# Two-layer graph network: the stage between the layers moved into the first layer's walk

## The edit

A block whose last edge has been summed goes through the middle stage during the first layer. At items 0, 2 and 4 of each body a step handles one block, whose place is read from a table `block_i` that VectorE makes before the walk; a block may be handled more than once, the last time with its full sums, so there are 375 steps and two more behind the walk, against 98 blocks. On TensorE a step has the linear map of this block, then the transposition of the block before it, and then that one's map `w_up`. Each step stores 128 rows of `x1_table` and 128 rows of `up_table`. `agg` gets a margin of 128 columns, and a step sets the columns one block behind its own to zero. The second half of `agg` is set to zero by VectorE once the first table is stored, ahead of the first walk, and the plan and `block_i` are made behind that; ScalarE waits for `block_i` before it makes the first `picks`. The second layer's first ends and attributes are loaded ahead of the last steps, its first `edge_attr_8` behind the last store. The weights `w_out` are put together behind the second layer. In the walk the one-hot matrix of the next item is made behind the addition.

```diff
 # TensorE
+            def turn_rows(t):
+                after(pe, pe_turn, st_normed, t)
+                pe.wait_ge(h_copied, t)
+                nc.tensor.transpose(b_turned, h_st, ident[:, :]).then_inc(st_turned, 1)
+            def linear(t):
+                pe.wait_ge(x1_out, t)
+                pe.wait_ge(st_in, t + 1)
+                mm(b_lin, sums_st, w_t[:, :], start=True, stop=False)
+                mm(b_lin, ones[0:1, :], bias_row[0:1, :], start=False, stop=True).then_inc(lin_done, 1)
+            def table_rows(t):
+                pe.wait_ge(up_out, t)
+                pe.wait_ge(h_copied, t + 1)
+                mm(b_up, h_turn, w_up[:, :], start=True, stop=True).then_inc(up_done, 1)
...
+                                if j in STEPS:
+                                    t = (p * NBODY + n) * NST + STEPS.index(j)
+                                    linear(t)
+                                    turn_rows(t)
+                                    table_rows(t)
 # ScalarE
+            def up_rows(t):
+                after(act, act_turn, up_done, t + 1)
+                after(act, act_turn, up_stored, 16 * t)
+                copy(up_st, b_up, scale=INV_UP).then_inc(up_out, 1)
+            def step(t, at):
+                after(act, act_turn, lin_done, t)
+                copy(sums_st, agg[:, ds(at, P)]).then_inc(st_in, 1)
+                after(act, act_turn, st_var, t + 1)
+                nc.scalar.activation(deviations[:, 0:1], spread[:, 0:1], ACT.Sqrt).then_inc(st_sd, 1)
+                up_rows(t)
+                after(act, act_turn, st_scales, t + 1)
+                nc.scalar.activation(h_st, x1_st, ACT.Relu, bias=scales[:, 1, 0:1], scale=scales[:, 0, 0:1]
+                                     ).then_inc(st_normed, 1)
...
+                            if L.n == 0 and j in STEPS:
+                                seq = n * BODY + j
+                                after(act, act_turn, L.added, p * (NIT + 1) + seq + 2)
+                                at = act.value_load(block_i[0:1, ds(seq + 1, 1)], min_val=0, max_val=NODES - 2 * P)
+                                step((p * NBODY + n) * NST + STEPS.index(j), at)
 # VectorE
+            def copy_turned_rows(t):
+                dve.wait_ge(st_turned, t + 1)
+                dve.wait_ge(up_done, t)
+                v.tensor_copy(h_turn, b_turned).then_inc(h_copied, 1)
+            def step(t, at):
+                dve.wait_ge(lin_done, t + 1)
+                dve.wait_ge(x1_stored, 16 * t)
+                dve.wait_ge(st_normed, t)
+                v.tensor_tensor(x1_st, b_lin, arena[:, ds(at, P)], ALU.add).then_inc(x1_out, 1)
+                if not isinstance(at, int):
+                    v.tensor_copy(agg_all[:, ds(at, P)], zeros[:, :])
+                dve.wait_ge(x1_out, t + 1)
+                v.bn_stats(stats[:, 0, :], x1_st).then_inc(st_stats, 1)
...
+                v.tensor_scalar(spread[:, 0:1], moments[:, 0, 1:2], EPS, None, ALU.add).then_inc(st_var, 1)
+                copy_turned_rows(t)
+                dve.wait_ge(st_sd, t + 1)
+                v.reciprocal(scales[:, 0, 0:1], deviations[:, 0:1]).then_inc(st_inv, 1)
...
+                        add_sums(L, p, seq, j)
...
+                        make_hot(p, seq + 1, n + (j + 1) // BODY, (j + 1) % BODY)
+                        if j in STEPS:
+                            at = dve.value_load(block_i[0:1, ds(seq + 1, 1)], min_val=0, max_val=NODES - 2 * P)
+                            step((p * NBODY + n) * NST + STEPS.index(j), at)
...
+                    dve.wait_ge(table_ready, 1)
+                    v.memset(agg[:, NODES:2 * NODES], 0.0)
                 with dve.Fori(0, passes) as p:
+                    make_plan(L, p)
                     floats(L, p, 0)
+                    next_plan(L, p)
+                    if L.n == 0:
+                        make_blocks(L, p)
 # SyncE
+            done = passes * NBODY * NST
+            sp.sem_inc(layers[1].turned, 1)
+            load_edges(layers[1], 0, 0, feats=False)
+            store_x1(done, LAST * P)
...
+            store_up(done + 2, (LAST + 1) * P)
+            after(sp, sp_turn, x1_stored, 16 * (done + 2))
+            after(sp, sp_turn, up_stored, 16 * (done + 3))
             sp.sem_inc(table_ready, 1)
+            load_edges(layers[1], 0, 0, ends=False)
```

More of the change, by code:

```diff
@@ L53, in build_gnn @@
     PREPS = M + 1
+    STEPS = (0, 2, 4)
+    NST = len(STEPS)
+    LAST = NB - 2
     h0_table = nc.dram_tensor("h0_table", (NODES, P), f32, kind="Internal").ap()
@@ L66, in build_gnn @@
         arena = sb("arena", [P, NODES])
-        agg = sb("agg", [P, 2 * NODES])
+        agg_all = sb("agg", [P, P + 2 * NODES])
+        agg = agg_all[:, P:P + 2 * NODES]
         rows = sb("rows", [P, SLOTS, P])
@@ L87, in build_gnn @@
         base_neg = sb("base_neg", [1, NIT + 26])
+        block_i = sb("block_i", [1, NIT + 1], i32)
+        block_f = sb("block_f", [1, NIT + 1])
         small = sb("small", [P, 4])
@@ L146, in build_gnn @@
         b_mlp, b_turn = bank[6], bank[7]
+        sums_st, x1_st, h_st, h_turn, up_st = (scratch[:, P * i:P * (i + 1)] for i in range(5))
+        b_lin, b_turned, b_up = (bank[i][:, 0:P] for i in range(3))
         x_zeroed = sem("x_zeroed")
@@ L168, in build_gnn @@
         table_ready = sem("table_ready")
[L169 to L172, removed]
+        st_in = sem("st_in"); lin_done = sem("lin_done"); x1_out = sem("x1_out"); st_stats = sem("st_stats")
+        st_var = sem("st_var"); st_sd = sem("st_sd"); st_inv = sem("st_inv"); st_scales = sem("st_scales")
+        st_normed = sem("st_normed"); st_turned = sem("st_turned"); h_copied = sem("h_copied")
+        up_done = sem("up_done"); up_out = sem("up_out"); x1_stored = sem("x1_stored"); up_stored = sem("up_stored")
         fin_staged = sem("fin_staged"); fin_x = sem("fin_x"); fin_ready = sem("fin_ready")
@@ L185, in __init__ @@
                 self.plan_step = s("plan_step")
+                self.plan_next = s("plan_next")
+                self.blocks = s("blocks")
                 self.meta_in = s("meta_in")
+                self.ef_in = s("ef_in")
                 self.floats = s("floats")
@@ L257, in _, with load_edges @@
                          [(raw_ends[:, 0, :], src), (raw_ends[:, 1, :], dst), (raw_ea[0:MT], ea4)]]
-            def load_edges(L, prep, macro):
+            def load_edges(L, prep, macro, ends=True, feats=True):
                 after(sp, sp_turn, L.turned, L.rounds * prep + 1)
-                for to, of in edge_data[L.n]:
-                    sp.dma_start(to, tiles(of)[ds(MT * macro, MT), :]).then_inc(L.meta_in, 16)
-                if L.n == 1:
+                if ends:
+                    for to, of in edge_data[L.n]:
+                        sp.dma_start(to, tiles(of)[ds(MT * macro, MT), :]).then_inc(L.meta_in, 16)
+                if feats and L.n == 1:
                     items = ea8.rearrange("(i t b e) c -> i t b (e c)", b=16, e=8, t=G)
@@ L268, in load_edges @@
                             sp.dma_start(raw_ef[q:q + PAIRS * (IM - 1) + 1:PAIRS, :, k, :],
-                                         items[ds(IM * macro, IM), min(2 * q + k, G - 1), :, :]).then_inc(L.meta_in, 16)
+                                         items[ds(IM * macro, IM), min(2 * q + k, G - 1), :, :]).then_inc(L.ef_in, 16)
             def load_all_edges(L):
@@ L277, in load_all_edges @@
                     load_edges(L, L.preps_before(p) + PREPS, 0)
-                after(sp, sp_turn, L.meta_in, 16 * L.loads * (L.preps_before(passes) + 1))
+                after(sp, sp_turn, L.meta_in, 16 * 3 * (L.preps_before(passes) + 1))
+                if L.n == 1:
+                    after(sp, sp_turn, L.ef_in, 16 * 2 * PAIRS * (L.preps_before(passes) + 1))
             sp.sem_inc(layers[0].turned, 1)
@@ L293, in _ @@
             passes = sp.value_load(small_i[0:1, 0:1], min_val=1, max_val=PASSES)
[L294 to L302, removed]
@@ L303, in _, with store_x1, store_up, store_body @@
-            sp.wait_ge(x1_stored, 16 * NBG)
+            L = layers[0]
+            def store_x1(t, at):
+                after(sp, sp_turn, x1_out, t + 1)
+                sp.dma_start(x1_table[ds(at, P), :], x1_st).then_inc(x1_stored, 16)
+            def store_up(t, at):
+                after(sp, sp_turn, up_out, t + 1)
+                sp.dma_start(up_table[ds(at, P), :], up_st).then_inc(up_stored, 16)
+            def store_body(p, m, c):
+                n = m * CH + c
+                for q, j in enumerate(STEPS):
+                    t = (p * NBODY + n) * NST + q
+                    item = n * BODY + j
+                    block_at = lambda i: sp.value_load(block_i[0:1, ds(i, 1)], min_val=0, max_val=NODES - 2 * P)
+                    store_x1(t, block_at(item + 1))
+                    store_up(t, block_at(item if q == 0 else item - 1))
@@ new lines, in _ @@
+            with sp.Fori(0, passes) as p:
+                load_edges(L, L.preps_before(p) + 1, 1)
```

(191 more changed lines are left out.)

31 lines of the change are left out of this document (11 added, 20 removed).

## The computation

```python
h = maximum(layernorm(x), 0)
x = x + segment_sum(edge_weight[:, None] * h[src], dst) @ W.T + b        # first layer

h = maximum(layernorm(x), 0)                                             # second layer
s, v = h[:, :32] @ W_up_s / sqrt(32), (h[:, 32:] by threes) @ W_up_v / sqrt(32)
w = silu(silu(edge_attr_8 @ A1 + b1) @ A2 + b2) @ A3                     # weights of each edge
m = products of s[src], v[src], edge_attr_4 and w
x = x + segment_sum(m, dst) @ W_out / 10 / sqrt(64)
```

## Where the time went without the edit

| | |
|---|---|
| median of 3 runs | 8232.62 us (8232.42 to 8233.53) |
| profiled execution | 8235.03 us, span 8233.3 us |
| GpSimd busy | 5941.4 us (72%) |
| TensorE, VectorE, ScalarE busy | 5217.8 (63%), 3654.6 (44%), 2991.5 us (36%) |
| gathers of the first layer | 3125, 2956.0 us busy, 1020.7 us idle before them |
| gathers of the second layer | 3125, 2953.4 us busy, 1002.5 us idle before them |
| busy of 200 us, 2050 to 2250 (first layer) | GpSimd 151.24, TensorE 78.33, VectorE 46.79, ScalarE 7.25 |
| busy of 200 us, 6000 to 6200 (second layer) | GpSimd 151.24, TensorE 176.58, VectorE 137.64, ScalarE 142.99 |

### One profiled run, no edit

One profiled execution on the slowest core, in us unless ns is written; L12 is line 12 of the kernel. 1 busy time (PEld: TensorE's weight loads), 2 busy tenths in 40 slices (PEclk: granted clock), 3 DMA queues, 4 the chain that ended last, 5 costly groups with the idle time before them and its releaser, 6 DMA issues.

```text
span 8233.3 us, 137632 instructions
## 1 busy us (share of the span) xinstructions
PE 5217.8 (63%) x28267; PEld 4503.8 (55%) x28267; DVE 3654.6 (44%) x11935; ACT 2991.5 (36%) x9290; POOL 5941.4 (72%) x6273
## 2 busy tenths in 40 slices
PE   2433343343343343343678888888888888888887
PEld 2333333333333333333567777777777777777776
DVE  3222222222222222222346666666666666666664
ACT  2000000000000000000247676676676667667665
POOL 5777777777777777777337777777777777777773
PEclk9999999999999999999879999999999999999999
DMA  4222222222222222222122222222222222222223
GB/s 106 54 54 53 53 54 53 53 54 53 54 54 54 53 54 54 53 54 53 49 72 57 57 62 57 57 62 57 57 62 57 57 62 57 57 61 58 57 58 94
DMA packets 358741, 482.72 MB, mean 59 GB/s; under 512 B 171005, under 2 KB 252561, under 8 KB 358592
## 3 DMA queue, kind: packets, MB, share of 16 engines
q0 software_dynamic: 200000, 410.00, 19.0%
q1 hardware_dynamic: 157044, 70.83, 3.2%
q10 hardware_dynamic: 1676, 1.67, 0.1%
HBM read 456.42 MB, written 25.67 MB: 59 GB/s over the span
## 4 chain that ended last, share of the span: by engine, by line
POOL 43%; issue 30%; PE 14%; ACT 6%; DMA 2%; POOLq 2%; ACTq 2%; DVE 1%; SPq 0%; DVEq 0%
POOL rows L364 43%; PE bank L930 4%; ACT arena L373 3%; PE bank L868 3%; PE bank L879 2%; PE bank L862 2%; DMA rows<-up_table,picks 2%; ACT arena L447 1%; POOLq L218 1%; PE bank L843 1%; PE bank L855 1%; ACTq L373 1%; DMA out_dram<-arena 1%; ACT agg L392 1%; PE bank L969 0%
## 5 line engine op out<-in xcount | busy, mean ns | idle before, releaser
L364 POOL DMA_INDIRECT rows<-h_table,picks x3125 | 2956.0, 946 | 1020.7 <-issue 951.9
L364 POOL DMA_INDIRECT rows<-up_table,picks x3125 | 2953.4, 945 | 1002.5 <-issue 930.1
L918 PE MATMUL bank<-hot,rows 128*128 128x64 f32 x6250 | 1482.7, 424 | 2371.8 <-DMA rows<-h_table,picks 2371.8
L918 PEld LDWEIGHTS bank<-hot,rows 128*128 128x128 f32 x6250 | 1379.8, 329 | 2477.3 <-issue 1972.5
L373 ACT ACTIVATE arena<-rows,arena 128x128 f32<-128x128 f32 x6250 | 1784.9, 362 | 51.4 <-issue 18.4
L930 PEld LDWEIGHTS bank<-hot,scratch 128*128 128x128 f32 x12500 | 1624.2, 198 | 318.5 <-DVE scratch L722 187.0
L373 ACT ACTIVATE picks<-src_t 128x5 int32 (+1 forms) x1260 | 260.4, 207 | 4216.7 <-DMA rows<-h_table,picks 3649.8
L930 PE MATMUL bank<-hot,scratch 128*128 128x64 f32 x12500 | 1607.6, 277 | 118.4 <-DVE scratch L722 118.4
L668 DVE TENSOR_TENSOR agg<-bank,agg 128x64 f32 x626 | 140.6, 225 | 2852.0 <-PE bank L918 2851.2
L879 PE MATMUL bank<-a_pair,scratch 128*128 128x256 f32 (+1 forms) x3756 | 984.3, 372 | 0.0
L708 DVE TENSOR_REDUCE arena<-arena 128x64 f32<-128x192 f32 x1250 | 535.0, 428 | 804.4 <-ACT arena L373 789.8
(11 more groups left out here) (95 smaller groups left out, 1921.3 us busy)
## 6 DMA issues: line engine op xcount, KB each, us to landing
rows<-h_table,picks POOLq DMA_INDIRECT x3125, 2.5
rows<-up_table,picks POOLq DMA_INDIRECT x3125
arena<-in_edge_attr_dram SPq DMA_DIRECT2D x162, 100.0 KB
arena<-in_edge_attr_dram SPq DMA_DIRECT2D x27, 250.0 KB
h_table<-agg SPq DMA_DIRECT2D x14, 448.0 KB, 6.1
x_table<-arena SPq DMA_DIRECT2D x14, 448.0 KB, 3.0
up_table<-agg SPq DMA_DIRECT2D x14, 448.0 KB, 3.0
arena<-x_table SPq DMA_DIRECT2D x14, 448.0 KB, 3.9
```

Of the source, the lines that this page charges most:

```text
L364: pool.indirect_dma_start(out=rows[:, s, :], out_offset=None, in_=L.table[:, :], in_offset=bass.IndirectOffsetOnAxis(ap=picks[:, s:s + 1], ...
L918: last = mm(b_sums[j][:, 0:W], rows[:, G * j + t, :], hot[:, third, t, :], start=t == 0, stop=t == G - 1)
```

## Expected

GpSimd's gathers were taken to set both walks' pace, with the gap between them on the path; 8232.6 less 187 for the gap plus 18 at the start gave about 8064 us; predicted 8065, range 8040 to 8180.

## Measured

Change in run time: -2.2%.

The kernel takes 8050.43 us (median of 4 runs, 8049.61 to 8050.80) against 8232.52 us before (median of 4 runs): a ratio of 0.9779, 95% interval 0.9762 to 0.9796. The profiled execution took 8050.12 us, its span is 8048.3 us.

What follows compares the result with a forecast made beforehand.

Steps and rivals of the forecast that it cites:

- The walk keeps GpSimd's pace: First walk: it keeps GpSimd's pace, 31.3 us a body, only if three steps fit in that.
- The fit is narrow: Steps in the walk: 8 us apart, 10.4 with an item between, 29 us a body, so three fit narrowly in 31.3.
- The chance given to a slower kernel: First walk: costlier handovers make a body 34 us, 125 bodies add 340 us, 8400 us; slower had chance 0.16.
- What is left of the gap: Between the walks: last item, three steps, last block's transposition, map and store, 27 us to the last store's landing.
- 7 us more: Second layer's first feature load: its 9.11 us of issuing no longer delay the row numbers, a gain of 7 us.
- 187 forecast: Gap between the walks: feature load begins 180 us earlier, plus 7 us for row numbers no longer delayed.
- The start: Ahead of the first gather: VectorE's zeroing, 10.6 us, with plan, block table and picks behind it, about 18 us later.

## Looking back

### Why the prediction was right, and where it was off

The main cause of the gain is the gap between the two walks. GpSimd's gathers set the pace of both walks, and between them it gathered nothing for 226.9 us before the change and 31.2 after: -195.7 us of a span that fell by 185.0 (the medians fell by 182.1). The stage that filled the gap now runs inside the first walk, in 375 steps that each take one block through it, at three of the five items that make one body of the walk (31.3 us). The prediction named this gap as the thing that goes, and said that the middle stage would be paid for in a walk whose other engines wait.

- **The walk keeps GpSimd's pace.** Forecast, and so measured: 3903.4 us from first to last gather against 3907.0, with the 375 steps in it. A kernel with four steps a body took 8051.35 us, no more than the 8050.43 with three.
- **The fit is narrow: this step failed.** The prediction put consecutive steps 8 us apart, 10.4 where an item lies between, and 29 us of a body's 31.3. It counted three register loads in a step at up to 1.74 us each; a trace of before has no step to read them from. With a step at every item the distance was 6.0 us inside a body and 6.8 across its end, and the idle time at two of those loads was 0.85 and 0.53 us. With four steps a body the distance where an item lies between went down to 8.4 us. Even the kernel with five steps lost only 77.6 us (8128.04 us, one run), where one item in 25, which also prepares edge data, took 11.1 us. The chance given to a slower kernel rested on this estimate and was too high: four steps a body, 34.4 us by it (three times 8, and 10.4), cost nothing.
- **What is left of the gap.** Forecast: 27 us from the last gather to the last store's landing, where the load of the features begins. Measured: 24.0 us, 4004.83 to 4028.82. Forecast: 7 us more because issuing that load no longer delays the row numbers. Measured: from the load's first issue to the features' first transposition on TensorE 20.4 us before (4196.06 to 4216.42) and 10.4 after (4028.82 to 4039.25), 9.9 us less.
- **The features, not the first gather, set the second walk.** The prediction reckoned from the load of the features and not from the gap, and so did not count the whole 195.7: GpSimd then fills its row buffers and waits for products, 17.0 us in all instead of 13.0. Net of that 4.0 us the gap is worth 191.7 us, against 187 forecast. With the features loaded twice, one load behind the other, the first gather of layer two stayed, those waits grew by 9.5 us and the time by 10.3 us.
- **The start.** Forecast 18 us later, measured 19.5 (80.93 to 100.45 us); VectorE's zeroing of 12544 columns took 10.51 us, forecast 10.6. That these microseconds are on the path was shown by zeroing in 25 slices inside the walk: 8034.3 us by ScalarE and 8034.7 by VectorE, with the first gather at 84 us, 16 us earlier.
- **Not in the sum.** 12.8 us: the first walk 3.5 shorter, the second 4.5 shorter apart from those waits, and 4.7 behind the last gather. The gathers themselves were busy 3.7 and 4.5 us less in the two layers, which lies within what they differ by from one execution to the next. Of the 4.7, 1.7 are where the first output of the final stage comes 5.2 us behind the last sum instead of 6.9: TensorE starts there 0.3 us earlier, the plan for a further pass being no longer made, and in the 3.7 us ahead of that output its granted clock was 1.00, the higher of its levels (2.4 GHz), against 0.62 before. That part is luck: six further kernels, with the same final stage, had 0.50 to 0.74 there and took 5.9 to 7.0 us, and 97.9 to 100.8 us behind the last gather, against 96.7 after the change and 101.4 before. The other 3.0 were not traced to a cause. With these the forecast of 8065 us lay 15 us above the time, inside its range of 8040 to 8180.

### What to carry to other kernels

Where one engine sets the pace of two stages, look for the stretch between them in which it does nothing, and move that work under its pace; it is free as long as its serial chain, not its busy time, fits between two of the pacing engine's items, and buffers even out a long item. Read a chain's length from a run in which it is saturated, and at every kind of place: here 6.0 us inside a body, 6.8 across its end, and 11.1 at the item with more to do, for which five steps left no room. Then see what the second stage waits for next, which need not be its first instruction, and look for long zeroings by VectorE beside GpSimd's gathers: one of 10.5 us held them up, 25 short copies of zeros did not.

### What the hardware showed unexpectedly

A single VectorE zeroing of 12544 columns, 10.51 us by its row, held one of GpSimd's indirect gathers for 11.21 us, where others took 0.94; with 25 copies of zeros of 0.68 us each in its place the mean gather stayed at 945 ns, and none beside a copy took over 0.95. The zeroing may have begun before its row does: VectorE's instruction ahead of it ended at 84.03 us and the zeroing at 97.10, 13.07 us later, and two gathers in that time, at 84.16 and 85.60 us, were not held. Before the change the reverse can be seen: while GpSimd zeroed for 7.57 us, VectorE's copy of 32 x 32 took 7.38 us, and 0.17 us in the kernel after, where GpSimd zeroes nothing there.

```profile
3994.91 7.57 POOL L348 MEMSET agg<- 128x8960 f32 x1 [6.06 <-DVEq L766]
...
3995.13 7.38 DVE L773 COPY w_out<-raw_w_out 32x32 f32<-32x32 f32 x1 [0.59 <-DVE flag L648]
```

The Trainium skill, page "SBUF — State Buffer", section "SBUF: two separate sides", describes a port pair that VectorE and GpSimd share, locked by one of them for a whole instruction, and GpSimd as unable to write descriptors while VectorE runs an instruction in a two-port mode; the stalls of 11.21 and 7.38 us, beside instructions of 10.51 and 7.57 us, agree with a lock. The Trainium skill, same page, section "Who interferes with whom", excepts an instruction of VectorE with at most one input from SBUF outside the two-port modes. Here a zeroing without any input stood beside the held gather; in which mode it ran, no row states. If it was outside them, the page and this measurement differ, and the measurement decides.
